# Cross-attention layer: key units of 512 instead of 448, one per step, and another order at the border between heads

**Profile.** The page is one execution under the profiler, slowest core; times in us unless marked ns, Lnnn a source line. Parts: engine busy times, 40 slices in busy tenths (PEclk is TensorE's granted clock), DMA queues, the critical chain, the costliest instruction groups (busy, mean ns, idle before and its releaser), DMA issues.

```text
span 205.1 us, 5762 instructions
## 1 busy us (share of the span) xinstructions
PE 188.6 (92%) x2468; PEld 99.4 (48%) x2468; DVE 146.9 (72%) x202; ACT 134.5 (66%) x272; POOL 86.0 (42%) x80
## 2 busy tenths in 40 slices
PE   7999999889889989999989999998997999887993
PEld 2254668644344434444434444444443466554882
DVE  5459788699898989989979979998980010355373
ACT  2265544767778968968977986996898867122330
POOL 6465568002099999878999990000000000101000
PEclk9999999999999999999999999999999999999999
DMA  6953139993993162253353004000000020000000
GB/s 198 415 152 55 28 51 100 222 415 105 378 274 114 17 245 54 80 151 138 102 136 127 3 3 157 3 0 3 0 3 5 2 54 0 0 3 2 3 3 6
DMA packets 6073, 19.53 MB, mean 95 GB/s; under 512 B 1952, under 2 KB 2720, under 8 KB 5664
## 3 DMA queue, kind: packets, MB, share of 16 engines
q1 hardware_dynamic: 4528, 13.79, 22.7%
q0 software_dynamic: 1232, 4.46, 7.3%
q10 hardware_dynamic: 288, 0.92, 1.5%
HBM read 14.31 MB, written 3.25 MB: 86 GB/s over the span
## 4 chain that ended last, share of the span: by engine, by line
PE 65%; DMA 10%; ACT 7%; issue 7%; DVE 5%; SPq 4%; POOL 1%; POOLq 0%; ACTq 0%; DVEq 0%
PE acc L1087 21%; PE ring L1071 16%; PE p L1042 9%; ACT probs L871 6%; DMA key_parts<-kparts 6%; PE ring L1002 5%; SPq L698 3%; DVE mx L930 3%; DMA wa<-a_in 2%; PE p L387 2%; DMA kst<-key_parts 2%; PE p L409 2%; PE ring L409 1%; PE p L1002 1%; PE acc L409 1%
## 5 line engine op out<-in xcount | busy, mean ns | idle before, releaser
L930 DVE TENSOR_REDUCE mx<-p 128x2 f32<-128x896 f32 x112 | 119.0, 1089 | 13.8 <-PE p L1042 10.8
L871 ACT ACTIVATE probs<-ring 128x512 f32<-128x512 f32 (+1 forms) x208 | 108.4, 574 | 25.6 <-PE ring L1071 22.3
L1071 PE MATMUL ring<-qmax,kst 64*128 64x128 f16 x784 | 62.3, 219 | 4.7 <-ACT probs L871 4.1
L1087 PE MATMUL acc<-probs,vall 128*18 128x256 f32 x768 | 58.3, 385 | 0.4
L1071 PEld LDWEIGHTS ring<-qmax,kst 64*128 64x128 f16 x784 | 34.1, 94 | 49.1 <-ACT probs L871 41.7
L1042 PE MATMUL p<-kst,qraw 64*128 64x448 f16 x224 | 45.3, 353 | 2.8 <-DVE mx L930 1.9
L569 POOL TENSOR_TENSOR rstd<-veps,power 64x1 f32<-64x1 f32 x3 | 1.7, 557 | 67.6 <-DVE veps L577 65.3
L797 POOL TENSOR_SCALAR ctxT<-ctxT 128x1024 f32<-128x1024 f32 (+1 forms) x9 | 23.6, 2623 | 7.1 <-DMA ctxT<-w_in 6.6
L1042 PEld LDWEIGHTS p<-kst,qraw 64*128 64x128 f16 x224 | 15.9, 93 | 15.3 <-issue 5.6
L1087 PEld LDWEIGHTS acc<-probs,vall 128*18 128x18 f32 x768 | 14.3, 96 | 11.1 <-issue 1.5
L789 POOL DMA_DIRECT2D ctxT<-w_in x9 | 5.6, 619 | 16.7 <-DMA key_parts<-kparts 14.6
(11 more groups left out here) (198 smaller groups left out, 168.7 us busy)
## 6 DMA issues: line engine op xcount, KB each, us to landing
kst<-key_parts SPq DMA_DIRECT2D x12, 392.0 KB, 4.3
ctxT<-w_in POOLq DMA_DIRECT2D x8, 512.0 KB, 4.5
ctxT<-ctx_in SPq DMA_DIRECT2D x5, 448.0 KB, 7.4
key_parts<-kparts SPq DMA_DIRECT2D x1, 1792.0 KB, 11.1
key_parts<-kparts SPq DMA_DIRECT2D x1, 1344.0 KB, 12.6
ctxT<-ctx_in ACTq DMA_DIRECT2D x2, 448.0 KB, 5.0
kst<-kparts SPq DMA_DIRECT2D x14, 56.0 KB, 2.2
wb<-b_in SPq DMA_DIRECT2D x1, 614.5 KB, 10.2
```

What stands on the lines that cost most here:

```text
L871: nc.scalar.activation(probs[:, q % PROBS, s, 0:n, :], ring[:, e % RING, 0:n * COLS].rearrange("p (i n) -> p i n", n=COLS), ACT.Exp, scale ...
L930: nc.vector.tensor_reduce(mx[:, g % 2, :, u], p1[:, n % 2, :, 0:UK], AX.X, ALU.max).then_inc(p1_empty, 1)
L1071: return pe.matmul(ring[:, entry(g, p, s) % RING, COLS * i:COLS * i + COLS], kst[tile(s), g % KBUF, P * t:P * t + P], qmax[tile(s), g % 2, :],
L1087: last = pe.matmul(sums_ps[row:row + 2 * VW, :, :], vall[:, t, g, :], probs[:, q % PROBS, :, i, :], start=(t < 4), stop=(t >= KT - 5), ski ...
```

**Timings so far.**

| | before |
|---|---|
| median of 3 runs | 209.91 us (206.27 to 209.97) |
| profiled execution, its own time | 206.92 us |
| its span in the profile | 205.1 us |
| TensorE busy | 188.6 us, 92% |
| VectorE busy | 146.9 us, 72% |
| ScalarE busy | 134.5 us, 66% |
| GpSimd busy | 86.0 us, 42% |
| VectorE busy, 90 to 110 us | 18.16 of 20 us |
| ScalarE busy, 90 to 110 us | 16.06 of 20 us |
| granted TensorE clock, whole span | 1.00 |

**Computes.**

```python
q = query @ qw.T + qb                      # query: 64 x 128 (after layer norm)
k = key @ kw.T + kb                        # key = value = ctx_1024: 6272 x 128
v = value @ vw.T + vb
# 16 heads, hd = 8, sd = 4
q1, q2 = (q[..., :sd], q[..., sd:])
k1, k2 = (k[..., :sd], k[..., sd:])
logits_1 = jnp.einsum('bhtd,bhsd->bhts', q1, k1) * SCALING
logits_2 = jnp.einsum('bhtd,bhsd->bhts', q2, k2) * SCALING
a1 = jax.nn.softmax(logits_1, axis=-1)
a2 = jax.nn.softmax(logits_2, axis=-1)
diff_weights = a1 - lam * a2
attn_output = jnp.einsum('bhts,bhsd->bhtd', diff_weights, v)
```

**Modification.** A unit of pass 1 and of the key projection has 512 keys instead of 448: 12 full units and one of 128 keys, 13 instead of 14, so that units, steps and value blocks are all 13. One unit is issued in each step, five ahead of the group instead of four (`AHEAD`), and it now stands behind the first two tiles of a step and before the values. The step with the single tile is the last but one, both heads' tile go into one entry and one exponential, and the row of maxima of the next group stands between the two. In the last group, the ring has five banks: the two of pass 1's first banks that are free by then are added. Eight value blocks instead of ten are projected before the first row of maxima, and five, instead of three, between the steps of the first group, into ring entries. The first context chunk is loaded in two halves, the key split goes to VectorE for eight units and to GpSimd for five (seven and seven before), and the sums of groups 1 to 6 (`sums`) are made after the last values, not between the last group's steps.

```diff
 KT = S // P
-CHUNKS = 7
-CK = S // CHUNKS
-U = 2 * CHUNKS
-UK = S // U
+UK = 512
+U = -(-S // UK)
+CK = 2 * UK
+CHUNKS = -(-S // CK)
...
-PAIRS = 13
-NT = 4
+NT = UK // P
 COLS = 2 * T
-RING = 3
+PAIRS = U
 PROBS = 8
 KBUF = 3
-AHEAD = 4
+AHEAD = 5
 LAG = 2
-FIRST_VALUES = 4
+FIRST_VALUES = 3
 SPLIT1 = 4 * CK
-PER_SLOT = 2 * PAIRS + 1
-LAST_E = PER_SLOT * GROUPS - 1
+
 
 ORDER = [(x.rstrip("0123456789"), int(x.lstrip("kvmqx") or 0)) for x in (
-    "k0 k1 x k2 q0 k3 q1 k4 k5 k6 m0 k7 m1 k8 v0 m2 k9 m3 k10 v1 m4 k11 m5 k12 v2 m6 k13 m7 v3 "
-    "m8 v4 m9 v5 m10 v6 m11 v7 m12 v8 m13 v9 m14 m15").split()]
+    "k0 k1 x k2 q0 k3 q1 k4 k5 m0 k6 m1 k7 m2 k8 m3 v0 k9 m4 k10 m5 v1 k11 m6 k12 m7 v2 m8 v3 m9 v4 m10 v5 m11 v6 "
+    "m12 v7 m13 m14").split()]
 UNITS = [x for x in ORDER if x[0] in "kv"]
 FIRST_PASS1 = sum(1 for x in ORDER[:ORDER.index(("m", 1))] if x[0] in "kv")
 UNIT_BANK = []
 for n in range(len(UNITS)):
     allowed = (4, 5, 6, 7) if UNITS[n][0] == "v" else (4, 5, 6, 2, 3) if n < 5 else (4, 5, 6)
     UNIT_BANK.append(min(allowed, key=lambda b: max([m for m in range(n) if UNIT_BANK[m] == b], default=-1)))
+FIRST_ISSUED = sum(1 for x in ORDER if x[0] == "m")
+POOL_SPLITS = [3, 5, 7, 9, 11]
+DVE_SPLITS = [u for u in range(U) if u not in POOL_SPLITS]
+
+
+STEPS = list(range(PAIRS - 2)) + [PAIRS - 1, PAIRS - 2]
+LATE_V = {1: 8, 3: 9, 5: 10, 7: 12, 9: 11}
+ENTRIES = [("max", 0)]
+for g in range(GROUPS):
+    for i, p in enumerate(STEPS):
+        if p == PAIRS - 1:
+            ENTRIES += [("max", g + 1)] * (g < GROUPS - 1) + [("pair", g, p, 0)]
+        else:
+            ENTRIES += [("pair", g, p, s) for s in range(2)]
+        if g == 0 and i in LATE_V:
+            ENTRIES.append(("values", LATE_V[i]))
+ENTRY = {x: n for n, x in enumerate(ENTRIES)}
+ENTRY_BANK = []
+for n, x in enumerate(ENTRIES):
+    allowed = (4, 5, 6, 2, 3) if x[:2] == ("pair", GROUPS - 1) else (4, 5, 6)
+    ENTRY_BANK.append(min(allowed, key=lambda b: (max([m for m in range(n) if ENTRY_BANK[m] == b], default=-1),
+                                                  allowed.index(b))))
...
-            for c in range(2):
-                load_context(act, c)
+            for u in range(2):
+                load_context(act, keys(u), u)
+            act.dma_start(wa[:, A_AT["wq"][0]:A_N], a_in[:, A_AT["wq"][0]:A_N]).then_inc(wq_in, 16)
...
+                nc.scalar.copy(qmax[:, g % 2, :], bank(ENTRY_BANK[e])[:, 0:COLS]).then_inc(ring_read, 1)
+
+            def exponents(g, i):
+                p, q = STEPS[i], PAIRS * g + i
                 n = len(tiles_of(p))
                 if q >= PROBS:
                     act.wait_ge(probs_free, q - PROBS + 1)
                 for s in range(2):
                     e = entry(g, p, s)
-                    act.wait_ge(ring_full, e + 1)
-                    nc.scalar.activation(probs[:, q % PROBS, s, 0:n, :],
-                                         ring[:, e % RING, 0:n * COLS].rearrange("p (i n) -> p i n", n=COLS),
-                                         ACT.Exp, scale=SUB ** -0.5 / MSCALE).then_inc(ring_read, 1)
+                    src = bank(ENTRY_BANK[e])
+                    if n == NT:
+                        act.wait_ge(ring_full, e + 1)
+                        nc.scalar.activation(probs[:, q % PROBS, s, :, :], src.rearrange("p (i n) -> p i n", n=COLS),
+                                             ACT.Exp, scale=SUB ** -0.5 / MSCALE).then_inc(ring_read, 1)
+                    elif s == 0:
+                        act.wait_ge(ring_full, e + 1)
+                        nc.scalar.activation(probs[:, q % PROBS, :, 0, :],
+                                             src[:, 0:2 * COLS].rearrange("p (s n) -> p s n", n=COLS),
+                                             ACT.Exp, scale=SUB ** -0.5 / MSCALE).then_inc(ring_read, 1)
 
...
+            def last_tile(g):
+
+                e = entry(g, PAIRS - 1, 0)
+                entry_free(e)
+                logits(g, PAIRS - 1, 0, 0).then_inc(first_head, 1)
+                if g < GROUPS - 1:
+                    max_row(g + 1)
+                else:
+                    sums(pe, 0)
+                pe.wait_ge(first_head, g + 1)
+                logits(g, PAIRS - 1, 1, 0).then_inc(ring_full, 1)
...
-                nc.vector.tensor_reduce(mx[:, g % 2, :, u], p1[:, n % 2, :, 0:UK], AX.X, ALU.max).then_inc(p1_empty, 1)
+                nc.vector.tensor_reduce(mx[:, g % 2, :, u], p1[:, n % 2, :, 0:width(u)], AX.X,
+                                        ALU.max).then_inc(p1_empty, 1)
...
-            issued = 1 + max(u for k, u in ORDER if k == "m")
-            waiting, used = [], 0
+            issued = FIRST_ISSUED
+            waiting = []
             for g in range(GROUPS):
-                for p in range(PAIRS):
+                for i, p in enumerate(STEPS):
                     if g == 0:
-                        ready = 0 if p < FIRST_VALUES else min(2, p - LAG + 1 - used)
-                        target = issued + 1 + (p % 4 == 3)
+                        ready = 0 if i < FIRST_VALUES else min(2, len(waiting) - LAG + 1)
+                        target = issued + 1 + (i % 4 == 3)
                     else:
-                        ready = (1, 1, 0, 2)[p] if p < 4 else 1
-                        target = U * (g + 1) + AHEAD + (p + 1) * U // PAIRS
-                    if p == 0:
-                        pe.wait_ge(ring_read, row_entry(g) + 1)
+                        ready = (1, 1, 0, 2)[i] if i < 4 else 1
+                        target = U * (g + 1) + AHEAD + i + 1
+                    if i == 0:
+                        pe.wait_ge(ring_read, ENTRY["max", g] + 1)
                     if p == PAIRS - 1:
-                        if g < GROUPS - 1:
-                            max_row(g + 1)
-                        for s in range(2):
-                            entry_free(entry(g, p, s))
-                            logits(g, p, s, 0).then_inc(ring_full, 1)
+                        last_tile(g)
                     else:
                         entry_free(entry(g, p, 0))
-                        for i in range(2):
-                            logits(g, p, 0, i)
-                    if p not in (0, PAIRS - 1):
-                        for _ in range(ready):
-                            values(*waiting.pop(0))
-                            used += 1
-                    if p < PAIRS - 1:
-                        entry_free(entry(g, p, 1))
-                        for s, i in ((1, 0), (0, 2), (1, 1), (0, 3)):
-                            last = logits(g, p, s, i)
-                        last.then_inc(ring_full, 1)
-                        for i in (2, 3):
-                            last = logits(g, p, 1, i)
-                        last.then_inc(ring_full, 1)
-                    if p in (0, PAIRS - 1):
-                        for _ in range(ready):
-                            values(*waiting.pop(0))
-                            used += 1
-                    waiting.append((g, p))
-                    if g == 0 and p < len(LATE_V):
-                        t0, nt = LATE_V[p]
-                        if p > 0:
-                            pe.wait_ge(v_read, V_BLOCKS + p)
-                        else:
-                            bank_read(pe, 7)
-                        project_values(t0, nt, bank(7))
+                        for j in range(2):
+                            logits(g, p, 0, j)
                     while issued < min(target, U * GROUPS):
                         pass1(issued)
                         issued += 1
-                    if g == GROUPS - 1:
-                        if p == 4:
-                            pe.wait_ge(p1_empty, U * GROUPS)
-                            pe.wait_ge(d_in_s, 16)
-                            pe.matmul(bank(1)[0:H, 0:2 * T - 1], d_("table", 32), d_("onehot", 32),
-                                      start=True, stop=True).then_inc(rel_ps, 1)
-                            pe.wait_ge(b_in_s, 16)
-                        if 5 <= p < 5 + GROUPS - 1:
-                            sums(pe, p - 5)
+                    if i != 0:
+                        for _ in range(ready):
+                            values(*waiting.pop(0))
+                    if p < PAIRS - 1:
+                        entry_free(entry(g, p, 1))
+                        for s, j in ((1, 0), (0, 2), (1, 1), (0, 3)):
+                            last = logits(g, p, s, j)
+                        last.then_inc(ring_full, 1)
+                        for j in (2, 3):
+                            last = logits(g, p, 1, j)
+                        last.then_inc(ring_full, 1)
+                    if i == 0:
+                        for _ in range(ready):
+                            values(*waiting.pop(0))
+                    waiting.append((g, i))
+                    if g == 0 and i in LATE_V:
+                        e = ENTRY["values", LATE_V[i]]
+                        entry_free(e)
```

(85 more changed lines are left out.)

173 lines of the change are left out of this document (78 added, 95 removed).

**Predicted.** The prediction took VectorE and ScalarE, side by side, to bound the kernel where the change acts, with VectorE bounding 6.5 groups. Its terms, -3.3 - 2 + 1 = -4.3 us, led from 209.9 to 205.6 us, between 201.5 and 209.5.

**After the run.** The kernel now needs 8.1% more time.

| | before | after |
|---|---|---|
| median | 208.53 us (206.27 to 209.97) | 224.24 us (221.72 to 226.02) |
| ratio, undisturbed runs alone | | 1.0807, interval 1.063 to 1.0984 |
| profiled execution, span | 206.92 us, 205.1 us | 224.44 us, 222.6 us |
| TensorE, VectorE, ScalarE busy | 188.6, 146.9, 134.5 us | 197.2, 146.4, 133.9 us |
| granted TensorE clock, whole span | 1.00 | 0.96 |

The account below looks back on a forecast made before the run.

Parts of the forecast that it names:

- the largest term of its sum: In the 6.5 groups that VectorE bounds: a group's period falls from 16.5 to about 16.0 us, 3.3 us in all.
- the strongest way to the other side: In each step, unit, values and ring banks in series on TensorE: 0.1 us handoffs, 9 us with late value blocks; 214.7 us.
- the border: Between groups: last tiles share a bank and an exponential, a full pair follows, maxima come earlier; within the 3.3 us gain.
- the start: Before the first row of maxima: two value blocks and one reduction fewer, an earlier projection, perhaps 2 us gained.
- That VectorE bounds the groups: Even stretch: VectorE and ScalarE both bound the kernel; 512-key units make VectorE clearly slower per step, its units back to back.
- The sums: Behind the last values: twelve matmuls move there, up to 2.3 us, half under ScalarE's last copy, so plus 1 us.
- the reduction work: VectorE's maxima per group: wider units don't remove it, 15.2 us before and 15.25 us with 512-key units.

**Why the prediction was wrong.**

The prediction was 205.6 us, about 4 us less than the 209.9 known then; measured were 224.24 us, 15.7 us more than the 208.53 of before. The step that failed is the largest term of its sum: it took VectorE as what bounds the groups, expected a group to fall from 16.5 to 16.0 us, 3.3 us in all, and put the new place of the unit of pass 1 in TensorE's order at nothing. Measured, a group took 17.74 us, and groups 2 to 6 alone 5.6 us more than before (88.29 against 82.66).

**The main cause is where the unit of pass 1 stands in a step.** Put back to the end of the step, with all else as changed, the kernel took 216.78 instead of 224.24 us, and a group 16.81 instead of 17.74 us. With the unit behind the first two tiles, TensorE can't start it until ScalarE has read a ring bank, and the values and the last six tiles can't start until the unit is through. So its time lies in the loop from one exponential to the filling of the bank for the exponential after next: 1.44 us, with 1.08 us for the pair itself 2.52 us for two steps, 1.26 us for one. With the unit behind the last tiles TensorE does it while it would wait for the bank in any case, and a step is what ScalarE needs, 1.136 us. The prediction had this as the strongest way to the other side, with 0.1 us in each step, 9 us in all, ending at 214.7 us, and gave 0.10 to slower by over 2%. The size in a step was near (1.25 less 1.14 us), the chance was not: the lengths of the loop's pieces stand in the trace of before and could have been added up. The end was not near either, since the border and the start were forecast as gains.

**The second cause is the small step, the one with a group's single tile, last but one.** The prediction expected the new border, with units matched to steps, to bring most of the gain. Putting that step last again, after unit and value blocks were put back, took the span of the profiled execution from 212.3 to 208.4 us and a group from 16.81 to 16.19 us, 3.1 us of the 3.9 in groups 2 to 6. With a full pair behind the row of maxima ScalarE waits 2.38 us per border for TensorE, with the small step last 1.61 us. The reason for the difference wasn't tried further; that the last group's end is also a full pair, with a wait of 0.90 us of TensorE ahead of the last values, is in the trace.

**The third is the start.** The prediction gave two value blocks and one reduction fewer before the first row of maxima, with a projection that starts earlier, a gain of about 2 us. The row came 0.9 us later. The first unit of the second group stands just before it and waits for stacked keys that a DMA brings; they were there at 36.04 us before and at 36.92 us after, so the row came later by as much as the keys did. The value blocks had filled the time up to then at no cost. Without them TensorE stood idle for 2.65 us, its clock was at 1.2 GHz from 38.5 to 43 us, and the blocks had to be made inside group 0, which took 23.37 instead of 18.98 us. Putting the blocks back kept the clock up from 37 to 50 us and group 0 took 2.0 us less than with the unit alone put back, but the next DMA, of the third group's keys, then made TensorE wait 1.45 us, the clock fell behind that wait, and group 1 took 2.3 us more. The span became 3.6 us shorter, but only 0.8 us of that lies before the last row of maxima.

**That VectorE bounds the groups** was the premise of the sum, and it was wrong. It was the busier one of VectorE and ScalarE: 18.16 of 20 us before and 17.16 after, from 90 to 110 us. With a quarter of each reduction left out (0.96 instead of 1.223 us) the changed kernel took 223.44 us and a group the same 17.74 us, and with the unit at the end the short reduction brought nothing either (217.1 us, 16.8 us per group). The Trainium skill, Perfetto Trace Analysis, section Identifying the Most-Contended Engine, takes occupancy as the measure for VectorE, ScalarE and GpSimd and says to optimize the engine with the highest first. That isn't borne out here, and the measurement decides: VectorE, busier than ScalarE, had a quarter of its reductions to spare. GpSimd was busier than both, 18.41 of 20 us from 90 to 110 us in the changed kernel, but it isn't the limit either: from 130 to 150 us it does nothing, as this line shows (TensorE, weight loads, VectorE, ScalarE, GpSimd busy), and the rows of maxima at 132.59 and 150.33 us stand 17.74 us apart all the same.

```profile
130.00:150.00 20.00, 17.81 (x259) 7.38 (x255) 17.01 (x16) 15.66 (x32) 0.00 (x0) 1.00 0.12 42
```

The Trainium skill, Perfetto Trace Analysis, section Optimization Strategy, says that a gap which repeats on an engine that should be full can mean too few PSUM buffers. The gap is there, 0.17 us of ScalarE in each step; it went away with the same three banks once TensorE's order changed.

**The sums** were priced at 1 us more for moving twelve matmuls behind the last values. They are 24 instructions, each float32 product being two, and 28 with the last group's took 4.93 us, with the clock falling to half on the way; at full clock, in the kernel with unit and value blocks put back, they took 3.29 us. But moving them back changed nothing (224.31 us): between the steps they cost 0.61 us for a group's four as well. The prediction counted what they add at the end and not what they free between the steps; the term is about nothing instead of 1 us.

**What held:** the reduction work stayed the same, 12 x 1.223 + 0.43 = 15.1 us per group against 15.2. And the rest of the change does shorten a group: with unit, value blocks and small step in their old places a group took 16.19 us, 0.33 less than before the change and near the 16.0 forecast. Whether the units of 512 keys, the one exponential for both last tiles, or pass 1 running five units ahead instead of four does it wasn't taken apart. Over the whole kernel that is used up elsewhere: in the profiled executions the row of maxima of the second group comes 3.4 us later (58.95 against 55.58 us), with TensorE's wait for the third group's keys at 2.05 us instead of 0.89, and the part behind the last sums takes 2 us more (31.38 against 29.33), with the clock at half for part of it. The whole kernel then took 209.28 us against 210.18 by the medians and 1.3% more by the ratio (interval 0.5 to 2.1%): it is not faster.

By the profiled spans, the three parts put back one after another gave 6.7, 3.6 and 3.9 us, together 14.2 of the 17.5 us between the spans of 222.6 and 205.1 us. The medians of these kernels split it as 7.5, 1.7 and 5.8 us, so the first share holds within 1 us and the other two only within about 2 us.

**What to carry to other kernels.**

When several engines pass buffers round in a ring, an instruction's cost depends on whether it stands before or behind the wait for the buffer: write down the loop (read, refill, all that the issuing engine does in between, next read) and divide by the number of steps in it, before and after a move. Work that is independent of the ring belongs right ahead of the wait, where it fills idle time. To tell which of two nearly full engines sets the pace, shorten the work of one of them in an experiment: occupancy doesn't tell, not even at 86% (17.16 of 20 us). And before work is moved out of a stretch, look at which transfer the stretch ends with; if the transfer doesn't come earlier, the moved work is only added elsewhere.

**What the runs showed of the hardware.**

The granted clock fell to half in two ways. At the start it followed a wait of 2.65 us in which TensorE did nothing; with that wait cut to 0.87 us it stayed at 1.00. The length of the last wait alone doesn't tell, though. With unit and value blocks put back the clock fell behind a wait of 1.45 us (0.57 on average from 56 to 64 us); with the small step last as well, it stayed at 1.00 from 50 to 75 us, behind one of 2.05 us. And in the last group the clock fell to half behind a wait of 1.18 us with the unit alone put back (0.71, 0.50, 0.50 and 0.59 in the four microseconds from 166 to 170 us), but not behind the same 1.18 us with the value blocks back too. At the end it fell though TensorE was busy without a gap. From the kernel with all three parts put back, the timeline and then the busy time by stretch (from and to, length, TensorE, weight loads, VectorE, ScalarE and GpSimd busy, all in us, then granted clock, DMA share and GB/s):

```profile
172.17 4.82 PE L414 MATMUL p<-wb,accs 128*128 128x9 f32 x28
```

```profile
170.00:175.00 5.00, 5.00 (x60) 4.14 (x56) 0.00 (x0) 2.10 (x5) 0.00 (x0) 0.87 0.00 0
175.00:180.00 5.00, 5.00 (x28) 4.09 (x27) 0.90 (x4) 0.00 (x0) 0.00 (x0) 0.50 0.00 0
180.00:185.00 5.00, 4.89 (x26) 3.06 (x26) 1.93 (x6) 0.97 (x5) 0.58 (x1) 0.61 0.00 0
```

The clock falls inside the block of 28 matmuls of nine columns each: 1.00 from 172 to 173 us, 0.83 in the next microsecond, 0.50 behind it. With only unit and value blocks put back, all 28 ran at 1.00 in 3.29 us, 0.12 us each, and the clock fell right behind them, to 0.81 from 182 to 183 us and 0.50 after that. Reciprocal to end took 31.38 us, against 29.33 in the kernel before, where the clock stayed at 1.00. With the sums between the steps instead, the fall came as well, there behind waits of 0.90 and 0.49 us, so these runs don't tell what sets it off at the end.

The Trainium skill, TensorE: Matmul & The Clock Gate, section Part 1: The HAM clock gate, tells of two states, 1.2 GHz when the array has been idle and 2.4 GHz when it has been busy. The fall at the start agrees with it, as it came behind a wait. The fall at the end does not show as idleness in the profile, whose busy share is 5.00 of 5 us there, so this share can't be taken for what the clock goes by.

With the unit at the end of a step its two matmuls of 512 columns start 0.11 us apart with matmuls of the second pass between them (91.41 and 91.52 us in that kernel's timeline, 0.38 us each): work for the two halves of the array's rows (`tile(s)` in the kernel) runs at once. In the changed place they start just as close (93.60 and 93.72 us), so the overlap isn't what differs.
